# A routed expert layer reworked: shared expert first, transposed threshold search, split end

### Which function is being tuned?

```python
def _L3_ffn_ref(x, proj_w, proj_b, expert_bias, fc1_w, fc1_b, fc2_w, fc2_b, sh1_w, sh1_b, sh2_w, sh2_b):
    E, K = (8, 2)
    ...
    s = jax.nn.sigmoid(xf @ proj_w.T + proj_b) + expert_bias
    probs = jax.nn.softmax(jnp.log(jnp.clip(s, 1e-12)), axis=-1)
    topk_w, topk_idx = jax.lax.top_k(probs, K)
    topk_w = topk_w / jnp.clip(topk_w.sum(-1, keepdims=True), 1e-12)
    ...
    cap = _capacity(N, K)                       # 1280 of 4096 * 2 pairs for each expert
    wmat = jnp.where(assigned, pair_w[None, :], -jnp.inf)
    kept_w, kept_pair = jax.lax.top_k(wmat, cap)
    ...
    h = jax.nn.gelu(jnp.einsum('ecd,ehd->ech', xe, fc1_w) + fc1_b[:, None, :], approximate=False)
    oe = jnp.einsum('ech,edh->ecd', h, fc2_w) + fc2_b[:, None, :]
    y = jnp.zeros((N, Cx), x.dtype).at[kept_tok.reshape(-1)].add((oe * kept_w[..., None]).reshape(-1, Cx))
    sh = jax.nn.gelu(xf @ sh1_w.T + sh1_b, approximate=False) @ sh2_w.T + sh2_b
    return (sh + y).reshape(Bx, Tx, Cx)
```

### What does the change do?

In layer 3, the shared expert's weights are loaded first and its groups run from the start of the layer, with the counting matmuls behind group 0 and VectorE's additions of groups 0 to 3 set between the steps of the routing. The search works on transposed weights: one partition for each pair of a block and an expert, so that one instruction compares and counts, and one matmul with a constant matrix adds. The kept weights are worked out inside the loop. The loop's second matmuls lag by two tiles, x is loaded two groups sooner in the order of the SP queue, experts are read four at a time, and VectorE copies the weights that GpSimd copied. GpSimd spaces the scatters and gathers by the tiles done. At the end the first choice is added before the last gathers. In attention 3, the two blocks of P V are issued in one slot.

```diff
@@ attention_small, TensorE
                     for m in range(TB):
-                        if (n := head(s, LAG_PV + m)) is not None and n % 4 == 3:
+                        if (n := head(s, LAG_PV + (0 if causal else m))) is not None and n % 4 == 3:
                             weigh(n // H, n % H // 4, m)
@@ routed_layer
-    XE, HT, WR = 3, 3, 4 if cap2 else 3
+    XE, HT, WR = 3, 4 if cap2 else 3, 6 if cap2 else 3
+    LAG = 2 if cap2 else 1
+    EARLIER, SECOND = 2, 6
+    KEEP_AT = 2 * SEARCH + 3
...
@@ SP queue
+                if cap2:
+                    for dst, src in shared:
+                        sp.dma_start(dst, src).then_inc(shared_in, 16)
                 for dst, src in early:
...
-                    for q in range(XE):
+                    for q in range(XE + EARLIER):
                         load_x(q)
                 for q in range(NQ):
                     store_y(q)
-                    if not tabular and q + XE < NQ:
-                        if q + XE == NQ // 2:
-                            sp.wait_ge(sent_of[1], 16 * NT)
-                        load_x(q + XE)
+                    if tabular:
+                        continue
+                    if q + XE + EARLIER < NQ // 2 or q + XE + EARLIER >= SECOND + XE + EARLIER + 1 and q + XE + EARLIER < NQ:
+                        load_x(q + XE + EARLIER)
+                    if q == SECOND:
+                        sp.wait_ge(sent_of[1], 16 * NT)
+                        for p in range(NQ // 2, q + XE + EARLIER + 1):
+                            load_x(p)
@@ GpSimd
-                for t in range(UPFRONT):
+                for t in range(NT):
+                    after(pool, h_psum, t - UPFRONT + 1)
                     scatter(1, t)
...
-                for i in range(0, HALF, 2):
-                    hold_weights(i)
...
+                for t in range(NT):
+                    pool.wait_ge(h_psum, Q - NT + t)
+                    fetch(0, t)
...
-                    if g:
-                        root(g - 1)
+                    if g >= 2:
+                        root(g - 2)
+                root(NG - 2)
                 root(NG - 1)
@@ TensorE
                 def tally(n):
                     pe.wait_ge(reached, n + 1)
-                    nc.tensor.matmul(bank[2][:, 0:E], consts["ones"][:], own[:], start=True, stop=True).then_inc(tallied, 1)
+                    nc.tensor.matmul(bank[2][:, 0:1], same[:], own[:], start=True, stop=True).then_inc(tallied, 1)
...
+                    pe.wait_ge(shared_in, SHARED)
                     shared_up(0)
-                    for c in range(NT // 4):
+                    shared_up(1)
+                    shared_down(0)
+                    count()
+                    for c in range(1, NT // 4):
                         if c + 1 < NT // 4:
                             shared_up(c + 1)
-                        if c == 0:
+                        if c == 1:
+                            turn_weights()
+                        if c == 4:
+                            pe.wait_ge(loaded, EARLY)
+                            pe.wait_ge(val_out, 1)
                             turn_biases()
                         shared_down(c)
...
+                    for i in range(Q + LAG):
+                        if i % QUAD == 0 and i < Q:
+                            for k, e in enumerate(experts_of(i // QUAD)):
+                                experts[i + k] = e
+                            if i // QUAD + 1 < NQ:
+                                turn(i // QUAD + 1)
+                        if i < Q:
+                            up(i, experts[i])
+                        if i >= LAG:
+                            down(i - LAG, experts[i - LAG])
+                        if i % 2 == 0 and 0 < i <= 2 * SEARCH:
+                            tally(i // 2 - 1)
+                        if i == KEEP_AT + 1:
+                            turn_flags()
+                        if i == KEEP_AT + 3:
+                            rank_ties()
+                    add_biases()
@@ VectorE
                 def search(m):
...
-                        nc.vector.tensor_tensor(reach[:], val[:], over_t(cand.bitcast(F32)), ALU.is_ge).then_inc(bis, 1)
-                        dve.wait_ge(bis, PER * m + 2)
-                        nc.vector.tensor_reduce(own[:], reach[:].rearrange("p t e -> p e t"), AX.X, ALU.add).then_inc(reached, 1)
...
+                        nc.vector.tensor_scalar(reachT[:], valT[:], cand.bitcast(F32)[:, 0:1], None, ALU.is_ge, ALU.add, accum_out=own[:, 0:1]).then_inc(reached, 1)
...
+                    mark_experts()
+                    take_shared(2)
+                    take_weights()
+                    take_shared(3)
                     table_biases()
-                    for c in range(NT // 4):
+                    for c in range(4, NT // 4):
                         take_shared(c)
...
+                    for i in range(0, WR, 2):
+                        hold_weights(i, (now + then)[i])
+                    take_xT(0)
+                    for i in range(Q + LAG):
+                        if i % 2 == 0 and i + WR < Q:
+                            if (i + WR) % QUAD == 0:
+                                then = experts_of((i + WR) // QUAD)
+                            hold_weights(i + WR, then[(i + WR) % QUAD])
+                        if i % QUAD == 0 and i // QUAD + 1 < NQ:
+                            take_xT(i // QUAD + 1)
+                        if i % 2 == 1 and i // 2 <= SEARCH:
+                            search(i // 2)
+                        if i % QUAD == 2 and i > QUAD:
+                            take_y(i // QUAD - 1)
+                        keep(i)
+                    take_y(NQ - 1)
+                    add_first(0)
+                    add_first(1)
+                    for g in range(NG):
+                        add_second(g)
+                        norm_stats(g)
+                        if g + 2 < NG:
+                            add_first(g + 2)
+                        if g:
+                            write(g - 1)
```

More of the change, by code:

```diff
@@ L1728, in routed_layer @@
         if cap2:
-            rows, y = sb("rows", [P, K, NT, P]), sb("y", [P, NT, P])
+            rows, y = sb("rows", [P, K, NT, P]), held["acc"]
             stats, mv, shift = sb("stats", [P, NT, 6]), sb("mv", [P, NT, 2]), sb("shift", [P, NT])
@@ L1752, in routed_layer @@
             pb, eb, column = sb("pb", [P, E]), sb("eb", [P, E]), sb("column", [P, 1])
-            bits = sb("bits", [P, SEARCH, E], I32)
+            bits, same = sb("bits", [P, SEARCH], I32), sb("same", [P, P])
+            valT, reachT, flagT = sb("valT", [P, 2 * P]), sb("reachT", [P, 2 * P]), sb("flagT", [P, 2, 2 * P])
+            flags = sb("flags", [P, 2, NT, E])
+            above, reach = flags[:, 0], flags[:, 1]
             b1r, b2r, oh, b1t = sb("b1r", [E, F]), sb("b2r", [E + 1, P]), sb("oh", [E, Q]), sb("b1t", [P, NF, Q])
-            cand, thr, step = sb("cand", [P, E], I32), sb("thr", [P, E], I32), sb("step", [P, E], I32)
-            own, need = sb("own", [P, E]), sb("need", [P, E])
-            reach, above, coef = te("reach"), te("above"), sb("coef", [P, NT, E + 1])
+            cand, thr, step = sb("cand", [P, 1], I32), sb("thr", [P, 1], I32), sb("step", [P, 1], I32)
+            own, need = sb("own", [P, 1]), sb("need", [P, E])
+            coef = sb("coef", [P, NT, E + 1])
             coefT = sb("coefT", [E + 1, NT, P])
@@ L1776, in routed_layer @@
             sem("x_psum"), sem("xT_out"), sem("h_psum"), sem("u_psum"), sem("silu_out"), sem("h_out"), sem("d_psum"), sem("y_out"))
-        fetched = [sem(f"fetched{g}") for g in range(NG)]
-        summed, stated, aggregated, var_ready, rooted, shift_ready = (
-            sem("summed"), sem("stated"), sem("aggregated"), sem("var_ready"), sem("rooted"), sem("shift_ready"))
+        fetched = [[sem(f"fetched{k}{g}") for g in range(NG)] for k in range(K)] if cap2 else None
+        stated, aggregated, var_ready, rooted, shift_ready = (
+            sem("stated"), sem("aggregated"), sem("var_ready"), sem("rooted"), sem("shift_ready"))
         if cap2:
@@ L1874, in _ @@
                     scatter(0, t)
-                for t in range(UPFRONT):
+                for t in range(NT):
+                    after(pool, h_psum, t - UPFRONT + 1)
                     scatter(1, t)
-                pool.wait_ge(tabled, 1)
-                pool.wait_ge(weights_in, LATE)
-                for i in range(0, HALF, 2):
-                    hold_weights(i)
[L1881 to L1892, removed]
+                for parity in range(2):
+                    pool.wait_ge(stored[parity], 16 * len(range(parity, NQ // 2, 2)))
+                for t in range(NT):
+                    pool.wait_ge(h_psum, Q - NT + t)
+                    fetch(0, t)
                 for i in range(2):
@@ L1961, in expert_of, with experts_of, turn_weights, turn_flags @@
```

(160 more changed lines are left out.)

73 lines of the change are left out of this document (29 added, 44 removed).

### What did one profiled run look like?

The page is one execution under the profiler, slowest core; times in us unless marked ns, Lnnn a source line. Parts: engine busy times, 40 slices in busy tenths (PEclk is TensorE's granted clock), DMA queues, the critical chain, the costliest instruction groups (busy, mean ns, idle before and its releaser), DMA issues. The chain is left out here.

```text
span 2813.3 us, 52467 instructions
## 1 busy us (share of the span) xinstructions
PE 2359.2 (84%) x17666; PEld 1638.6 (58%) x17666; DVE 1560.0 (55%) x4219; ACT 1564.5 (56%) x3796; POOL 1343.2 (48%) x2172
## 2 busy tenths in 40 slices
PE   6999999996476999995699679998897999955883
PEld 3666666664473666653699635554454677633762
DVE  3567667667214899996433265674001666540546
ACT  4666666664244999993355335677222477621442
POOL 2455455544327888851332365652001688633455
PEclk9999999998695999997799777999898999977995
DMA  4000000000313222203112142330001333111232
GB/s 157 1 1 1 1 1 1 1 1 19 113 51 88 77 70 72 75 24 120 35 45 45 45 119 83 90 97 19 7 0 32 106 99 93 48 55 36 82 106 64
DMA packets 106358, 153.42 MB, mean 55 GB/s; under 512 B 17188, under 2 KB 78518, under 8 KB 99062
## 3 DMA queue, kind: packets, MB, share of 16 engines
q1 hardware_dynamic: 93812, 127.29, 14.5%
q0 software_dynamic: 12288, 22.86, 3.4%
HBM read 100.91 MB, written 47.19 MB: 53 GB/s over the span
## 5 line engine op out<-in xcount | busy, mean ns | idle before, releaser
L993 DVE TENSOR_REDUCE A_nmax<-A_S 128x2 f32<-128x512 f32 (+1 forms) x512 | 312.3, 621 | 191.3 <-PE A_S L770 88.7
L181 POOL TENSOR_SCALAR A_prob<-A_prob,A_rinv 128x256 f32<-128x256 f32 x512 | 236.8, 483 | 342.5 <-DVE A_rinv L397 342.4
L922 ACT ACTIVATE A_PT<-A_E 128x512 f32<-128x512 f32 (+1 forms) x512 | 272.8, 549 | 158.1 <-PE A_E L793 77.0
L349 ACT ACTIVATE A_prob<-A_S,A_nmax 128x256 f32<-128x256 f32 x512 | 235.3, 478 | 4.9 <-DVE A_nmax L392 4.9
L1850 POOL DMA_INDIRECT L_xe<-rows,L_index x112 | 106.6, 952 | 236.8 <-PE L_k L1955 117.6
L392 DVE TENSOR_REDUCE A_nmax<-A_S 128x2 f32<-128x512 f32 x256 | 164.7, 685 | 94.1 <-PE A_S L268 94.1
L1590 DVE TENSOR_SCALAR_CACHE_REDUCE A_D<-A_S 128x256 f32<-128x256 f32 x512 | 193.5, 416 | 16.1 <-PE A_S L1373 15.0
L1988 PE MATMUL L_k<-L_w,L_hT 128*128 (+1 forms) x1216 | 174.4, 282 | 20.6 <-ACT L_hT L2101 14.1
L1596 DVE COPY A_PT<-A_T 128x512 f32<-128x512 f32 x256 | 174.9, 686 | 19.2 <-PE A_T L1386 18.7
L1386 PE MATMUL A_T<-ident_sb,A_D 128*128 128x128 f32 x1024 | 162.6, 283 | 27.0 <-ACT A_D L1515 14.5
L1988 PEld LDWEIGHTS L_k<-L_w,L_hT 128*128 128x128 f32 x1216 | 154.9, 196 | 26.9 <-ACT L_hT L2101 13.7
(11 more groups left out here) (406 smaller groups left out, 6083.6 us busy)
## 6 DMA issues: line engine op xcount, KB each, us to landing
A_QS<-stack_q SPq DMA_DIRECT2D x144, 192.0 KB
A_KS<-stack_k SPq DMA_DIRECT2D x144, 192.0 KB
results<-L_ye SPq DMA_DIRECT2D x48, 256.0 KB
stack_q<-A_parts SPq DMA_DIRECT2D x48, 192.0 KB
stack_k<-A_parts SPq DMA_DIRECT2D x48, 192.0 KB
L_w<-f_w SPq DMA_DIRECT2D x24, 256.0 KB, 6.9
sent<-A_zeros SPq DMA_DIRECT2D x10, 512.0 KB
L_xe<-sent SPq DMA_DIRECT2D x20, 256.0 KB
```

The lines of the kernel that those rows point to most:

```text
L181: nc.gpsimd.tensor_scalar(prob[:, n % NP, j, t, :], prob[:, n % NP, j, t, :], rinv[:, n % NP, j, t:t + 1], 1.0, ALU.mult, ALU.mult).then_i ...
L349: nc.scalar.activation(prob[:, n % NP, j, t, :], psS[n % 2][j][:, t, :], ACT.Exp, bias=nmax[:, n % NP, j, t:t + 1], scale=1.0, accum_out=r ...
L922: nc.scalar.activation(PT[:, n % RING, :], psE[n % 2][:, 0:BLOCKS, :].rearrange("p a b -> p (a b)"), ACT.Exp, scale=scale).then_inc(expd, 1)
L993: nc.vector.tensor_reduce(nmax[:, b % 2, :, h], view, AX.X, ALU.max, negate=True).then_inc(maxed, 1)
```

### How long did it take before?

| | |
|---|---|
| time, median of 3 | 2795.72 us |
| the profiled execution: its own time, its span | 2814.99 us, 2813.3 us |
| TensorE busy, mean granted clock | 2359.2 us (84%), 0.902 |
| VectorE, ScalarE, GpSimd busy | 1560.0, 1564.5, 1343.2 us |
| attention 3 ends, layer 3 begins | about 2480 us |
| first scatter of layer 3 | 2511.5 us |
| last tile of the loop evacuated | 2743.2 us |

### What was predicted before the run?

It took layer 3's hole during the scatters as mostly staying, TensorE's idle time as limiting the loop and GpSimd as pacing the end. Gains 14 + 15 + 5 = 34 us gave 2760 us, range 2724 to 2784.

### What happened to the run time?

The kernel now needs 1.9% less time.

The kernel after the change takes 2743.05 us (median of 8, 2740.47 to 2747.20) against 2795.1 us before (median of 8, 2791.66 to 2809.25): ratio 0.9805, 95% interval 0.9787 to 0.9823, so 52 us less.

The account below looks back on a forecast made before the run.

Parts of the forecast that it names:

- one to two groups more: Layer 3 before the loop: three of eight shared-expert groups run before the hole instead of one to two, about 7 us each.
- 14 us net: Layer 3 ahead of the expert loop: net gain from shared-expert groups run before the hole, less some 4 us on routing.
- the case that the hole goes (up to 44 us): Layer 3's hole: up to 44 us go if ScalarE and VectorE get their instructions before the scatters begin.
- The 4 us that it charged for the counting matmuls: Layer 3's routing chain: counting matmuls queue behind the first shared group, costing some 4 us.
- instruction fetch held up behind the scatters: Layer 3's hole before the loop: ScalarE (39.5 us) and VectorE (45.8 us) wait for instructions; most of it expected to stay.
- The strongest way to the other side: Layer 3's hole grows by some 45 us from more program to cross, time about 2806 us; slower given 0.05.
- Predicted were 15 us: Expert loop: sooner loads, one register load for four tiles and a lag of two return about 15 of 24 idle us.
- the waits for x: Expert loop: within TensorE's 24 idle us, weight loads wait for x, and VectorE's xT copy for the transposes.
- 5 us predicted: End of layer 3, paced by GpSimd: earlier sums and later roots give perhaps 5 us; all 32 gathers stay.
- about zero: Attention 3: the change there was forecast to gain about zero.

### Why was the prediction right, and where its steps were not?

The prediction was 2760 us (2724 to 2784) by a sum of 34 us; the time is 2743.05 us, 52 us less than before. Direction and range held. By the two profiles, the stage ahead of layer 3's expert loop gave 21.3 us where 14 were forecast, the loop 17.9 where 15 were, the end 6.1 where 5 were, and attention 3 gave 9.8 where nothing was; some 10 us of the 18 that were missed lie there.

**Main cause: work moved ahead of a hole.** While GpSimd runs its scatters up front, ScalarE and VectorE stand almost still (for 41.6 and 45.8 us in all before, 45.6 and 48.7 after), and the loop can't start until the shared expert is done behind this hole. The change lets TensorE do five of its eight groups before the hole ends, four of them ahead of it, where it did two; three are left behind it, 19.6 us in place of 39.8. With that order alone undone the kernel took 2764.0 us, 21 us of the 52 back. The prediction had this mechanism and sized it too small: it counted one to two groups more, at about 7 us each, and there were three. Its 14 us net do not follow from its own terms, since 10 to 15 less 4 is 6 to 11; what it added for the case that the hole goes (up to 44 us) it doesn't say, and that case did not come. The 4 us that it charged for the counting matmuls were 2.8 (the first scatter came 33.0 us after the layer's start, before 30.2).

**What the hole is.** The prediction read it as instruction fetch held up behind the scatters. That it hangs on the scatters is shown: with all scatters left out it vanished, and the kernel took 2690.3 us, 55 us less. That it is a fetch isn't shown. ScalarE and VectorE resume 5 to 6 us after GpSimd's last scatter of the stretch (2552.6 after 2546.7; before, 2569.7 after 2564.3), while the share of busy DMA was 0.15 to 0.22, and from 2505 to 2560 the trace after has two packets of the kind "instruction", one of 8 KB some 10 us ahead of the release and one of 16 KB behind it; without scatters five such packets passed from 2480 to 2525 and no such wait stood beside them. TensorE is slowed in the same stretch, so a cause that touches ScalarE and VectorE alone isn't enough. The Trainium skill (Runtime: NRT & Kernel Launch, Instruction fetch mechanics) says that each engine's instructions are refilled through a DMA queue of its own and that this is mostly hidden; no run here shows whether the refill is what waits. The Trainium skill (DMA: Bandwidth & Descriptors, Issuing engines are not separate DMA queues) says that transfers of all issuers interleave on the same 16 engines. By the busy share these engines were idle about four fifths of the hole, so that sharing their time alone hardly explains a wait of 31 us. What the scatters hold up stays open.

**The strongest way to the other side**, that TensorE and VectorE have more program to cross and the hole grows by 45 us, did not come: the hole ended 87.3 us after the layer's start, before 88.5 us.

**The loop: right size, by luck.** Predicted were 15 us, from loads of x issued sooner, one register read for four tiles and a lag of two; the loop gave 17.9 us by the profiles, but these parts do not make it up. The old kernel with the new loads gained 3.3 us in its loop, so the waits for x that the prediction read there were worth little; the new kernel with a register read for each tile took 2745.7 us and with a lag of one tile 2747.9 us, neither clear of 2743, with loops only 1.0 and 1.9 us longer. The early loads are needed all the same: without them the new loop ran in a circle of copy, store, load and transposes, about 10 us for four tiles, and the kernel took 2797.9 us, the whole gain lost. What gives the 12 us or so that are left is the longer rings, VectorE's copies of weights, the shorter search (0.48 us a step and 0.08 to read the count, in place of 0.43 and 0.62) or the new spacing of scatters and gathers; this is by elimination, and none was tried by itself. The timelines say where it lies: for 24 tiles in the middle of the loop TensorE took 39.5 us before (2657.1 to 2696.6) and 28.2 after (2614.6 to 2642.8), 11.3 of the 17.9 us. After, five of these six groups of four tiles took 4.46 to 4.60 us each: the last scatter was over, and the first gather came in the last of them. Before, only two ran free of scatters and gathers, at 5.74 and 5.79 us. So part of the gain is a longer free stretch, and part a faster pace in it. Of the 1.1 us that separate the pace of the old kernel with early loads (5.6 us) from 4.46, the register read shows about 0.4 and the lag 0.2 to 0.4 where each was undone alone, and the old loop still waits 0.36 us for a copied weight in each four tiles, which the new one doesn't in this stretch; that these add up is an estimate from the timelines, not a run.

**The end: 5 us predicted, 6.1 found.** GpSimd paces it as said, 40 instructions and 39.8 us busy of 64, before 39.6 of 69. Its last 32 gathers were issued from 2746.7 to 2796.2 before, with a wait of 3.4 us for VectorE ahead of the layer norm's first root, and from 2691.5 to 2736.2 after, without it: 49.5 and 44.7 us. No run undid this part alone.

**Attention 3: "about zero" was the step that failed.** The line that issues the two blocks of P V (attention weights times values) in one slot gave 9.8 us by the profiles, and with the two blocks of P V in two slots again the kernel took 2754.4 us, some 12 us more. With two slots the weight loads of P V wait 123 times for 0.16 us on "issue", 19.8 us in all; with both blocks in one slot there are 60 and 10.6 us, and the P V matmuls are busy 54.9 us in place of 68.2. The two figures overlap, since weights load while matmuls run, and can't be added up; the attention is 9.8 us shorter. What makes the turn costly is not separated: the P V matmuls differ from the score matmuls around them both in type (fp32, not bf16) and in tile (128 by 32). The rows for this stood in the trace before; the prediction read none of attention 3.

### What carries over to other kernels?

Where one engine's run of indirect DMAs holds up the others, count what independent work can be finished ahead of it and price it by what the engines do behind it; here that was about 6.5 us a group. A transfer order that looks like slack may be what keeps a loop from closing into a circle: follow the chain from a buffer's release through its store and load to the matmul that waits, once round, before counting what a sooner load is worth. Read the rows of every stage that a diff touches, even by one line: a change in how often TensorE turns from one kind of matmul to another showed here in the waits of its weight loads.

### What did the runs show of the hardware?

GpSimd's scatters (128 rows each, 0.96 us and 0.30 us between two) slow ScalarE, VectorE and TensorE, and not only where these need their data: with all 64 left out the kernel took 55 us less. In the hole TensorE issues one matmul in 2.1 to 3.5 us, and its granted clock is 0.50, the lower of its two levels, after it was busy for 7.7 of 20 us: the first 32 matmuls behind the hole take 6.07 us, the next 3.73. In the loop four tiles take about 6.2 us while scatters run and 4.46 us without, in this kernel behind its last scatter and in the one without scatters from its second group on; the timeline of TensorE after (groups of four transposes, the last scatter ending at 2614.2) shows the change of pace:

```profile
2590.43 0.60 PE L1958 MATMUL L_k<-ident_sb,L_xe 128*128 128x128 f32 x4
...
2594.18 0.68 PE L1999 MATMUL L_k<-L_xT,L_wr 128*128 128x128 f32 x4 [1.14 <-issue]
...
2596.66 0.60 PE L1958 MATMUL L_k<-ident_sb,L_xe 128*128 128x128 f32 x4
...
2620.37 0.60 PE L1958 MATMUL L_k<-ident_sb,L_xe 128*128 128x128 f32 x4
2624.82 0.60 PE L1958 MATMUL L_k<-ident_sb,L_xe 128*128 128x128 f32 x4
```

The slow groups hold waits of about 1 us on "issue", for nothing that the profile shows; in the stretch between the last scatter and the first gather (2638.9) TensorE's matmuls have none.
